# Clip and exponential of a pair's decays over 2048 columns at once, in a hybrid attention and state-space kernel

**Trace summary.** The page is one execution under the profiler, slowest core; times in us unless marked ns, Lnnn a source line. Parts: engine busy times, 40 slices in busy tenths (PEclk is TensorE's granted clock), DMA queues, the critical chain, the costliest instruction groups (busy, mean ns, idle before and its releaser), DMA issues. The chain is left out here.

```text
span 2576.8 us, 50024 instructions
## 1 busy us (share of the span) xinstructions
PE 2415.6 (94%) x14783; PEld 1220.9 (47%) x14783; DVE 1667.3 (65%) x2278; ACT 1431.4 (56%) x2074; POOL 1322.7 (51%) x1258
## 2 busy tenths in 40 slices
PE   5799999999999996889999999999999999999979
PEld 3244444444444442455555555455555555555544
DVE  4365566655656655677667677677676676776746
ACT  3355555555555551377467377376475574673742
POOL 2245555555555562148268177185383482681761
PEclk8799999999999997999999999999999999999979
DMA  4678888888888884055235144154253351451520
GB/s 111 204 210 240 238 242 238 240 244 233 243 233 233 234 227 141 1 139 139 62 101 140 32 127 122 40 135 101 60 137 72 90 138 49 112 140 28 135 58 33
DMA packets 398198, 367.31 MB, mean 143 GB/s; under 512 B 248930, under 2 KB 284338, under 8 KB 398146
## 3 DMA queue, kind: packets, MB, share of 16 engines
q1 hardware_dynamic: 365474, 252.87, 39.0%
q0 software_dynamic: 32672, 113.79, 13.6%
HBM read 178.86 MB, written 81.79 MB: 101 GB/s over the span
## 5 line engine op out<-in xcount | busy, mean ns | idle before, releaser
L1519 PE MATMUL bank<-xT_hi,w_pair 128*128 128x512 f16 x2048 | 630.7, 379 | 2.0 <-DVE conv L1884 2.0
L2103 POOL TENSOR_TENSOR g_t<-acum_slot,cb_diag 128x512 f32<-128x512 f32 x256 | 368.2, 1460 | 332.6 <-ACT acum_slot L1726 332.6
L948 ACT ACTIVATE probs<-bank 128x512 f32<-128x512 f32 x512 | 304.9, 597 | 359.2 <-PE bank L866 354.4
L1884 DVE SCALAR_TENSOR_TENSOR conv<-bank,chan,conv 128x510 f32<-128x510 f32 (+2 forms) x480 | 350.9, 744 | 113.0 <-ACT conv L1697 86.3
L1519 PE MATMUL bank<-xT_lo,w_pair 128*128 128x512 f16 x1024 | 388.1, 379 | 0.0
L1000 DVE TENSOR_REDUCE neg_max<-bank 128x2 f32<-128x512 f32 x512 | 324.4, 685 | 92.7 <-PE bank L846 92.3
L1519 PEld LDWEIGHTS bank<-xT_hi,w_pair 128*128 128x128 f16 x2048 | 201.0, 98 | 238.5 <-issue 9.4
L1657 PE MATMUL bank<-wout,gated_h 128*128 128x512 f16 x1024 | 306.0, 381 | 3.2 <-DVE gated_l L2081 2.5
L986 DVE SCALAR_TENSOR_TENSOR q_l<-bank,q_h 128x512 f16<-128x512 f32 x128 | 87.8, 686 | 197.5 <-ACT q_h L921 197.5
L2113 POOL TENSOR_TENSOR gated<-y,gate 128x512 f32 (+1 forms) x128 | 162.6, 1271 | 101.1 <-DVE y L1927 97.1
L2121 POOL TENSOR_TENSOR sq_sum<-sq_sum,y 128x512 f32<-128x512 f32 x128 | 196.5, 1535 | 32.4 <-ACT y L1736 22.4
(11 more groups left out here) (214 smaller groups left out, 4118.1 us busy)
## 6 DMA issues: line engine op xcount, KB each, us to landing
acum_slot<-acum_rows SPq DMA_DIRECT2D x128, 512.0 KB, 3.8
pair_raw<-_L_attn_b_in_proj_w_dram POOLq DMA_DIRECT2D x64, 512.0 KB, 5.8
pair_cut<-w_pair POOLq DMA_DIRECT2D x64, 512.0 KB, 3.6
rope_raw<-in_L_attn_a_Wq_rope_dram SPq DMA_DIRECT2D x64, 256.0 KB, 5.5
out_raw<-L_attn_b_out_proj_w_dram POOLq DMA_DIRECT2D x64, 256.0 KB, 6.6
q_b<-q_h SPq DMA_DIRECT2D x128, 128.0 KB, 2.3
q_a<-q_h SPq DMA_DIRECT2D x128, 128.0 KB, 2.4
q_a<-q_l SPq DMA_DIRECT2D x128, 128.0 KB, 2.6
```

Source lines behind the costliest of these rows:

```text
L948: nc.scalar.activation(probs[u][:, :, :].rearrange("p e q -> p (e q)"), st_bank[u % 2][:, :], ACT.Exp, scale=EXP_SCALE).then_inc(exp_done, 1)
L1519: last = nc.tensor.matmul(proj_bank(r, z, h)[:, :], x, w_, start=i == 0, stop=i == len(passes) - 1)
L1884: nc.vector.scalar_tensor_tensor(acc[:, :, back:], src[:, :, 0:256 - back], chan[:, ds(t0, 1), 3 - back], acc[:, :, back:], ALU.mult, ALU. ...
L2103: nc.gpsimd.tensor_tensor(g_t[u][:, :], acum_k[k][:, e, h * HALF:(h + 1) * HALF], cb_diag[:, 4 * h:4 * h + 4, :].rearrange("p t l -> p (t ...
```

**Old kernel.**

- median of 3 runs: 2574.85 us (2570.17 to 2576.22)
- the profiled execution's own time: 2578.36 us
- its span in the profile: 2576.8 us
- busy: TensorE / VectorE / ScalarE / GpSimd: 94% / 65% / 56% / 51%
- mean granted clock of TensorE: 0.976 of full speed

**Task.**

```python
dt = clip(softplus(dt + dt_bias), 0, 100)
A_dt  = (dt * -exp(A_log))...                    # per head (128 heads) and chunk of 128 tokens
A_cum = cumsum(A_dt, axis=-1)
L     = exp(_segsum(A_dt))                       # exp(A_cum[l] - A_cum[s]) for s <= l, else 0
Y_diag = einsum('bzlhn,bzshn,bhzls,bzshp->bzlhp', Cc, Bc, L, xch)
...
Y = Y_diag + Y_off + hs * D
g = Y * silu(gate)                               # then a norm over each of 8 groups
out = einsum('bsi,oi->bso', g_normed * norm_w, out_proj_w)
```

**Change tried.**

`decays`, which a step calls for the next pair, waits for both halves of the subtraction, then clips all 2 x 1024 columns in one operation and exponentiates them in one more. The semaphore of the decays rises by four at the end, where it rose by two after each half. The output stage keeps its operations per half.

```diff
             def decays(n, k):
-                for h in range(2):
-                    clip(n, k, h)
-                exponentials(n, k)
+                a = acum_k[k][:, :, :]
+                act.wait_ge(diff_done, n * 4 + 4 + CREDIT)
+                nc.scalar.activation(a, a, ACT.Relu, scale=-1.0).then_inc(clip_done, 2)
+                act.wait_ge(clip_done, n * 2 + 2)
+                nc.scalar.activation(a, a, ACT.Exp, scale=-1.0).then_inc(decay_done, 4)
```

**Predicted.** TensorE, busy almost throughout, was taken as the bound, with GpSimd's chain at the edge of binding. A delay of 0.1 to 0.2 us for 56 pairs made 6 to 11 us, less steps with slack: 2582 us, range 2571 to 2597.

**Outcome.** Slower: a run takes 0.64% more time than it did.

The changed kernel takes 2587.51 us (median of 5 runs, 2586.64 to 2593.39) against 2571.57 us before (5 runs, 2569.34 to 2576.22): a ratio of 1.0064, with a 95% interval of 1.0048 to 1.0081. It is about 16 us slower. The profiled execution took 2587.51 us by its own time; its span is 2586.0 us. That is only 9.2 us more than the span of the profiled execution before, mostly because that one reached the state-space layer late: its first products of B and C start at 1107.25 us, the changed kernel's at 1099.42 us, and those of the five experiments between 1099.7 and 1103.1 us.

What follows compares the result with a forecast made beforehand.

Steps and rivals of the forecast that it cites:

- The size of the operations: ScalarE's pair steps: 1024 more columns add 0.86 us, one 2048-column operation takes about 1.91 us, gaining about 0.17 us a pair.
- The path: Later weighing runs through GpSimd's sum of squares to VectorE's y, then TensorE, which waits for y 14.9 us in total.
- How much is swallowed, and where: GpSimd's weighing against VectorE's subtraction: about 0.8 us later release shrinks to 0.2 to 0.4 us at their end.
- halving: TensorE's delay returns to the decays two steps on, so half counts per step: 0.1 to 0.2 us for 56 pairs.
- the upper end of it: Range's top: nothing swallowed in the pair steps, 56 times 0.4 us, about 2597 us.
- The bet that a later start might end the collision: Weighing and subtraction no longer collide, GpSimd ends sooner, TensorE's 14.9 us of waits partly go: about 2567 us; faster 0.12.

**Why the prediction was right in its direction, and where its sum was short.**

**Main cause.** The change makes the kernel 16 us slower (2587.51 against 2571.57 us, ratio 1.0064, 1.0048 to 1.0081) because GpSimd gets the first half of a pair's decays about 0.85 us later. GpSimd needs only half of the columns first, but the semaphore rises when the whole operation is done: the exponential of 2048 columns ended at 1313.69 us, and the weighing of its first half began at 1313.77 us. With ScalarE's operations left as they were and GpSimd alone made to wait for both halves, the ratio was the same 1.0064; with the same four operations reordered so that the first half came earlier, the kernel took 2554.04 us against 2573.44 us; with the long clip but short exponentials it took 2574.03 us against the same 2573.44 us, no change beyond the noise.

**The size of the operations: right.** The forecast took 1.91 us for 2048 columns; 1.90 us (clip) and 1.91 us (exponential) were measured, so the exponential's first half is released 0.8 us later, as it said: from the clip's start to GpSimd's first weighing it was 4.44 us before and is 5.27 us after. The Trainium skill, "ScalarE: Activation LUTs", section "What ACT_TABLE_LOAD costs", gives 186 ns and 0.833 ns for each column for such an operation; that makes an estimate of 1.89 us, and the trace agrees within 0.02 us.

**The path: right, but not the only one.** The forecast named GpSimd's sum of squares, VectorE's y and TensorE's wait for it. TensorE's waits for y before its matmuls of the weighed decays grew from 23.4 to 35.2 us over the run:

```profile
L1550 PE MATMUL bank<-g_t,xdt 128*64 128x128 f32 x2048 | 141.8, 281 | 44.2 <-DVE y L1914 35.2 <-POOL g_t L2105 8.6
```

With the squares in buffers of their own, those waits were gone and the change cost 4.3 us by the medians instead of 16, or 8.3 us instead of 15.9 by the layer's stretch in the traces. So some 8 to 12 us went over this path. The rest took two ways that the forecast did not name: at a group's end over the sums of squares to the norm, and at the kernel's first pair straight from the weighing to TensorE.

**How much is swallowed, and where: wrong.** The forecast had the delay shrink to 0.2 to 0.4 us in every pair, by less collision of GpSimd's weighing with VectorE's subtraction, and half of that, 0.1 to 0.2 us, reach TensorE in each of 56 pairs, 6 to 11 us. There is no such even share, and no halving: where the delay gets through, 0.82 us of it arrive in one step. In the third to the sixth interval between the clips of a group's pairs all of it is swallowed (14.95, 15.38, 14.84 and 15.44 us before, 14.99, 15.34, 14.95 and 15.37 us after): the weighings shrink from about 3.5 to 2.75 us. In the second interval nothing is, for there the subtraction had ended before the weighing began: 14.79 us became 15.61. At a group's end 0.54 us are lost: counted from the seventh clip, the last sum of squares starts 22.29 us later where it was 21.75, and the square root of the norm 28.69 us where it was 28.15. That makes 1.4 us a group, 8.4 us for the six groups between the first and the last. It is luck that the forecast's 6 to 11 us for all eight groups are near that, since the loss comes from two places in a group and not from every pair. One pair's pictures, extended to all 56, hid this.

**Left out: the two ends.** The first group took 5.1 us more (146.08 to 151.22 us from its first products of B and C to its output stage). The kernel's first pair is a 57th whose decays the change merges, and it has no earlier work of TensorE to hide behind: there TensorE waited 2.25 us for the weighing itself, and no such wait stood before. First before, then after:

```profile
1117.69 1.06 ACT L1720 ACTIVATE acum_slot<-acum_slot 128x1024 f32<-128x1024 f32 x1 [0.82 <-DVE acum_slot L1906]
...
1125.32 1.09 PE L1550 MATMUL bank<-g_t,xdt 128*64 128x128 f32 x16
```

```profile
1111.96 1.91 ACT L1731 ACTIVATE acum_slot<-acum_slot 128x2048 f32<-128x2048 f32 x1 [2.93 <-DVE acum_slot L1908]
...
1119.77 1.09 PE L1550 MATMUL bank<-g_t,xdt 128*64 128x128 f32 x16 [2.25 <-POOL g_t L2105]
```

Here the long clip costs time too, as it waits for the second half's subtraction (2.93 us idle, 0.82 before). Counted from the first product of B and C, these matmuls began after 18.07 us before and after 20.35 us with the change; with the clip alone merged it was 19.17 us, and 18.48 us in a kernel that left the first pair as it was. So 0.7 to 1.1 of the 2.3 us are the clip's. When GpSimd was made to wait for both halves in all pairs but each group's first, the first group took 148.15 us, so about 3 us of its loss belong to that first pair.

The last group took 2.4 us more (174.51 to 176.92 us). Before its last pair TensorE has no next products to work on, and its wait for the weighing grew from 5.56 to 6.38 us. The other 1.6 us were lost between its clips: 0.8 us in the first two intervals, as in the other groups, and 0.9 us in the fourth and the sixth, where TensorE waited 0.61 and 0.60 us for y and had not waited before the change. Why the swallowing is incomplete there stays open. The first group's 5.1, six times 1.4 and the last group's 2.4 make 15.9 us, which is also the difference between the medians.

**The outcome.** The forecast of 2582 us stood about 7 us above the time it started from; the measured loss is 16 us. The time lies in the range because the upper end of it allowed for a delay that is not swallowed at all; the sum itself was short, as 7.5 us came in the first and the last group, which the forecast did not tell from the others. The bet that a later start might end the collision and make the kernel faster was half right: in the middle pairs the collision at the first weighing did go, but it gave back no more than the delay.

**What to carry to other kernels.**

Two operations merged into one also merge two releases: look whether a consumer starts on the first half, and when it starts, before counting the saving, which here was 0.17 us of an engine that waits anyway against 0.85 us of delay for one on the path. Read several pairs of a loop, the first and the last among them, before one pair's picture is multiplied by the count: swallowing can be complete in the steady pairs and absent at both ends. An edge that only recycles a buffer (y, held by its own squares) can be the one that binds; here cutting it was worth 30.7 us (2575.06 to 2544.41 us), more than the 19.4 us of releasing the first half early.

**What the runs showed of the hardware.**

A collision of GpSimd and VectorE shows as longer operations, not as idle time. VectorE's subtraction of two tiles in SBUF took 1.22 us alone and 2.33 us when it started 0.02 us behind a weighing of 1.27 us. The weighing behind it in turn took 2.26 us. In the kernels before and after the change and in the two that only move the release, the subtraction's mean over the run falls as the release comes later, from 1694 ns with the first half released early to 1554 ns before the change, 1348 ns after it and 1265 ns with GpSimd made to wait for both halves (first the group before, then after):

```profile
L1906 DVE TENSOR_TENSOR acum_slot<-acum_slot,steps 128x1024 f32<-128x1024 f32 x128 | 198.9, 1554 | 3.4 <-DMA acum_slot<-acum_rows 3.3
```

```profile
L1908 DVE TENSOR_TENSOR acum_slot<-acum_slot,steps 128x1024 f32<-128x1024 f32 x128 | 172.5, 1348 | 3.9 <-DMA acum_slot<-acum_rows 3.8
```

The Trainium skill, "SBUF — State Buffer", section "SBUF: two separate sides", says that VectorE with two inputs in SBUF and a GpSimd operation that reads SBUF exclude each other for a whole instruction; the trace agrees, since the rest of the weighing (1.25 us) and 1.22 us behind it make 2.47 us, near the 2.33 us measured. So a later start of GpSimd can cost nothing, as in the middle pairs. But later is no rule for less collision: with the squares in buffers of their own the mean was 1315 ns without the change and 1594 ns with it, so it depends on where the two engines meet in the step.

The time answered to the release in both directions. By the timeline's start of the second pair's weighing, counted from the clip before it, the release came after 3.57, 4.44, 5.27 and 5.47 us in the early, the unchanged, the changed and the late kernel, and a group took 176.85, 179.08, 180.46 and 180.92 us (means of the six stretches from one output stage to the next). Between neighbours that is 1.7 to 2.6 us a group for each microsecond of release.
